# An attention kernel on one core: half-height products in pairs, a shared prologue, five score banks and a ring of three

## The chip, the cores and the metric

The kernel runs on one core of one Trainium2 chip. The metric is the time of one execution in microseconds, the median over three runs. A core has the engines PE (TensorE: matrix products, with PEld for its weight loads), ACT (ScalarE), DVE (VectorE), POOL (GpSimd) and SP (SyncE, which here issues transfers). Each engine runs its own instructions in the order in which they are written, and waits on semaphores that the others raise.

## The reference

For a batch of 64 sequences of 128 tokens of width 128 the reference computes `x + tanh(g) * xattn(layernorm(x), ctx)` and adds to it a gated mixture of eight experts. `xattn` is two attention blocks, each followed by a small network of its own. The first, "a1", attends from the tokens to themselves with a mask; the second, "a2", attends from the tokens to a context of 77 rows of width 64:

```
q = einsum('bsc,hcd->bhsd', ln(x), wq); k, v = the same of ln(y) with wk, wv    # 16 heads of 32
a = softmax(q k^T * 32**-0.5);  a1 only: a = a * mask
x_out = x + (a v) @ li1_w + li1_b
out = x_out + gelu(ln(x_out) @ li2_w + li2_b) @ li3_w + li3_b
```

All data is fp32.

## The kernel before, in words

The program runs in stages with a barrier between them: `prepare` (loads, folding of the norm weights into wq, wk, wv), `attention` for a1, the small network of a1, `attention` for a2, the small network of a2, and the experts. The change touches `prepare` a little and rewrites `attention`.

`attention` works on 16 groups of four sequences. A group has four **periods**, one for each chunk `c` of four heads; period `n = 4g + c`. In a period these pieces of work follow one another:

- `scores` (PE, L422): 16 products of 32 rows, four heads side by side on the array, into four score banks `ps_s`.
- `maxima` (DVE, L677): the row maxima, one instruction for each head.
- `exps` (ACT, L578): for each head four exponentials with their row sums, then one increment of `exped`.
- `turn` (PE, L430): the four transposes of one head's exponentials, called t0 to t3, which DVE takes out (`take_turned`, L686 in a1, L690 in a2).
- `reciprocals` (DVE), `widen` (POOL, L843), `turn_rden` (PE, L438, "rd") and `take_rden` (ACT, L586) bring the denominators into the transposed form; `values` (PE, L448, "o") multiplies by the values, and `normalise` (DVE, L704) takes it out.
- `project_out` (PE, L456, "l") and `residual` (DVE) are the output projection of the group before.
- For the group after, one chunk each of the value, query and key products: `make_v` (L399), `make_q` (L405), `make_k` (L408), taken out by DVE (v) and ACT (q, k). At c = 0 the normed tokens of that group are transposed first (`turn_z`, in a2 `turn_y` too) and taken out by ACT.

PE's row in a period is t3 of period n-1, rd, (z, y), l, o, t0, v, t1, q, t2, k, and then the scores of period n+1. All but the scores go through a **ring** of PSUM banks: a piece takes the next bank, and PE waits until what lay in it has been taken out. The scores of a period wait until all four heads of the period before have been through `exps`:

```
pe.wait_ge(q_done, n + 1)
pe.wait_ge(k_done, n + 1)
if due(n * HPC):
    pe.wait_ge(exped, n * HPC)
```

ACT's row in a period is exps of head 0, the denominators of n-1, (z, y), exps of heads 1 to 3, q, k.

The norms of a group are made by DVE (`first_stats`, `first_aggr`, `second_stats`, ...) and POOL (`first_norm`, `affine`, `residuals`, `second_norm`; `scaled` at L783 subtracts the mean and multiplies by the inverse deviation) two groups ahead; those of groups 0 and 1 are made in a **prologue**, before the first period. In a2 the context has 64 channels, so that the key and value products have 64 rows and use half of the array's height.

Of the kernel before, what the change touches and what calls it, by code (L numbers as in the profile page):

```python
# [83 lines left out]
def prepare(nc, d, w):  # L84

    with ExitStack() as ctx:
# [8 lines left out]
        for a, _, cy in blocks:  # L95
            vecs[a] = dict(xg=sb(a + "_xg", [C, 1]), xb=sb(a + "_xb", [C, 1]), yg=sb(a + "_yg", [cy, 1]),
                           yb=sb(a + "_yb", [cy, 1]), g3=sb(a + "_g3", [C, 1]), b3=sb(a + "_b3", [C, 1]),
                           li2b=sb(a + "_li2b", [P, FC]))
# [9 lines left out]
        def load_block(eng, a):  # L108

            v, aw = vecs[a], w.attn[a]  # L110
            for dst, src in ((aw.wq, a + "_wq"), (aw.wk, a + "_wk"), (aw.wv, a + "_wv"), (aw.li2, a + "_li2_w"),
                             (v["li2b"], a + "_li2_b")):
                eng.dma_start(dst[:, :], d[src]).then_inc(loaded[a], 16)
            for dst, name in (("xg", "lnx_g"), ("xb", "lnx_b"), ("yg", "lny_g"), ("yb", "lny_b"),
                              ("g3", "ln3_g"), ("b3", "ln3_b")):
                eng.dma_start(v[dst][:, :], d[f"{a}_{name}"].rearrange("(p o) -> p o", o=1)).then_inc(loaded[a], 16)
            n_load[a] = 16 * 11

        @block.sync
        def _(sp):  # L120
            load_block(sp, "a1")
# [23 lines left out]
        def _(pool):  # L145
            load_block(pool, "a2")
# [24 lines left out]
        def _(pe):  # L171

            for a, _, cy in blocks:
                v, aw = vecs[a], w.attn[a]
                pe.wait_ge(loaded[a], n_load[a])
                for c in range(HC):
                    hd = slice(c * P, (c + 1) * P)
                    nc.tensor.matmul(ps_cols[a][:, c:c + 1], aw.wq[:, hd], v["xb"][:, :], start=True, stop=True)
                    nc.tensor.matmul(ps_cols[a][:, HC + c:HC + c + 1], aw.wk[:, hd], v["yb"][:, :],
# [4 lines left out]
                nc.tensor.matmul(ps_v[a][:, :], v["yb"][:, :].to_broadcast([cy, P]), aw.wv[:, :],  # L184
# [22 lines left out]
def attention(nc, d, w, name):  # L207
# [6 lines left out]
    NB = 4  # L214
    uses = []
    for c in range(HC):
        uses += [("t3", c), ("rd", c)]
        if c == 0:
            uses += [("z", 0), (None if self_attn else "y", 0)]
        uses += [("l", c), ("o", c), ("t0", c), ("b", c), ("t1", c), ("q", c), ("t2", c), ("k", c)]  # L220
    assert len(uses) * 2 % NB == 0

    with ExitStack() as ctx:
# [23 lines left out]
        st = sb("st", [P, BG, 6])  # L247
        mv = sb("mv", [P, BG, 2])
        veps = sb("veps", [P, BG])
        rstd = sb("rstd", [P, BG])  # L250
        st2 = sb("st2", [P, BG, 6])
        mv2 = sb("mv2", [P, BG, 2])
        veps2 = sb("veps2", [P, BG])
        rstd2 = sb("rstd2", [P, BG])
        z = sb("z", [P, BG, C])
        zT = sb("zT", [C, TOK])
        yT = sb("yT", [cy, BG * keys]) if not self_attn else zT
# [12 lines left out]
        ps_s = [ps(f"ps_s{j}") for j in range(HPC)]  # L270
# [24 lines left out]
        def index(what, c):  # L295
            return uses.index((what, c))

        def present(g, what, c):

            if what is None:  # L300
                return False
            if not isinstance(g, int):
                return True
            if what in ("rd", "t3", "o"):
                return g > 0 or c > 0
            if what == "l":
                return g > 1 or (g == 1 and c > 0)
            if what in ("z", "y", "b", "q", "k"):
                return g + 1 < G
            return g < G  # L310

        def bank_of(what, c, p):

            return ring[(p * len(uses) + index(what, c)) % NB]

        def emptied(g, what, c):

            n = g * HC + c
            if what == "rd":
                return norm_done, n  # L320
            if what == "t3":
                return turned_out, n * HPC
            if what in ("t0", "t1", "t2"):
                return turned_out, n * HPC + int(what[1]) + 1
            if what == "o":
                return oT_done, n
            if what == "l":
                return xo_done, (g - 1) * BG + c
            if what == "z":
                return zT_done, g + 2  # L330
            if what == "y":
                return yT_done, g + 2
            return {"q": q_done, "k": k_done, "b": v_done}[what], (g + 1) * HC + c + 1

        def wait_for_bank(pe, g, what, c):

            at = index(what, c)
            while True:
                at -= NB
                group = g  # L340
                i = at
                while i < 0:
                    i += len(uses)
                    group = group - 1
                if isinstance(group, int) and group < 0:
                    return
                if present(group, *uses[i]):
                    s, count = emptied(group, *uses[i])
                    if due(count):
                        pe.wait_ge(s, count)  # L350
                    return
# [28 lines left out]
        def _(pe):  # L380

            def turn_z(g, bank):

                pe.wait_ge(z_done, g + 1)
                for b in range(BG):
# [3 lines left out]
            def turn_y(g, bank):  # L389
                pe.wait_ge(y_done, g + 1)  # L390
                for b2 in range(BG // 2):
# [4 lines left out]
            def make_v(g, b, bank):  # L396
                if b == 0:
                    pe.wait_ge(zT_done if self_attn else yT_done, g + 1)
                nc.tensor.matmul(bank[0:keys, :], yT[:, bcols(b, keys)], aw.wv[:, :],  # L399
                                 start=True, stop=True).then_inc(v_mm, 1)  # L400

            def make_q(g, c, bank):
                if c == 0:
                    pe.wait_ge(zT_done, g + 1)
                nc.tensor.matmul(bank[:, :], aw.wq[:, bcols(c)], zT[:, :], start=True, stop=True).then_inc(q_mm, 1)  # L405

            def make_k(g, c, bank):
                nc.tensor.matmul(bank[:, 0:BG * keys], aw.wk[:, bcols(c)], yT[:, :],  # L408
                                 start=True, stop=True).then_inc(k_mm, 1)

            def scores(g, c, p):

                n = g * HC + c
                pe.wait_ge(q_done, n + 1)
                pe.wait_ge(k_done, n + 1)

                if due(n * HPC):
                    pe.wait_ge(exped, n * HPC)
                for b in range(BG):
                    for j in range(HPC):  # L420
                        rows = slice(j * HEAD_D, (j + 1) * HEAD_D)
                        last = nc.tensor.matmul(ps_s[j][:, bcols(b, keys)], q[p][rows, c, bcols(b)],  # L422
# [3 lines left out]
            def turn(n, j, bank):  # L426

                pe.wait_ge(exped, n * HPC + j + 1)
                for b in range(BG):
# [3 lines left out]
            def turn_rden(n, bank):  # L433

                pe.wait_ge(widened, n + 1)
                for b in range(BG):
# [4 lines left out]
            def values(n, c, p, bank):  # L441

                pe.wait_ge(turned_out, (n + 1) * HPC)
                for b in range(BG):
# [7 lines left out]
            def project_out(g, b, p, bank):  # L452
# [1313 lines left out]
```

## Time and profile before

| | us |
|---|---|
| median of three runs | 1993.61 (1991.55 to 1999.49) |
| the profiled execution | 1993.18 |
| its span | 1991.5 |
| attention of a1 (first statistics to last projection) | about 36 to 642 |
| attention of a2 | about 789 to 1376 |
| mean granted PE clock over the span | 0.938 of 2.4 GHz |

The page lists the busy time of each engine: PE 1709.8 us (86% of the span), DVE 1346.3, ACT 1277.3, POOL 834.5. These are averages over stages with different limits; the rows below look into the two attention stages, the only ones whose work changes after `prepare`.

### The profile page before, as it was taken

The page shows a single profiled execution, that of the slowest core. Times are in us where ns is not written, and L with a number is a line of the kernel's source. Part 1 is how long each engine was busy: PE and PEld are TensorE (multiplying, and loading weights), DVE is VectorE, ACT ScalarE, POOL GpSimd, SP SyncE. Part 2 cuts the span into 40 slices and gives each one's busy share as a digit, 9 for nine tenths or more (in the row PEclk, how much of TensorE's full clock was granted, in tenths as well). Part 3 has the DMA queues.
Part 4 walks back from the last instruction along what each step waited for, and adds up shares of the span by engine and source line. Part 5 has one row for each costly group of instructions (what it writes and reads, how often), then busy time and mean ns, then how long its engine had stood idle before and what let it go on. Part 6 is the DMA issues. An engine that isn't in the chain of part 4 may idle for free. (4 is left out here: it accounts for less than half of the span.)

```text
span 1991.5 us, 51143 instructions
## 1 busy us (share of the span) xinstructions
PE 1709.8 (86%) x17080; PEld 1285.9 (65%) x17080; DVE 1346.3 (68%) x3698; ACT 1277.3 (64%) x5559; POOL 834.5 (42%) x923
## 2 busy tenths in 40 slices
PE   2699999999996996799999999997998059999970
PEld 2366666666665664367676666675776049999970
DVE  1388888888886675377777777776676525676651
ACT  0488888888885442388888888884554037666650
POOL 4444354444411467333232323211222277775526
PEclk9899999999998998599999999998999569999995
DMA  3000000005200000000000000003100023434332
GB/s 85 12 7 13 7 9 10 7 13 160 60 2 2 1 1 4 4 3 5 4 5 4 5 4 5 2 2 94 41 27 22 19 84 117 120 113 123 103 86 80
DMA packets 111280, 72.96 MB, mean 37 GB/s; under 512 B 18208, under 2 KB 104224, under 8 KB 111072
## 3 DMA queue, kind: packets, MB, share of 16 engines
q1 hardware_dynamic: 97552, 46.92, 8.3%
q0 software_dynamic: 9824, 21.78, 3.8%
q8 instruction: 119, 1.95, 0.4%
q10 hardware_dynamic: 3696, 1.58, 0.3%
q14 instruction: 89, 0.73, 0.1%
HBM read 36.68 MB, written 33.55 MB: 35 GB/s over the span
## 5 line engine op out<-in xcount | busy, mean ns | idle before, releaser
L578 ACT ACTIVATE a_e<-a_ps_s,a_nmax 128x128 f32<-128x128 f32 (+1 forms) x2048 | 679.2, 387 | 149.9 <-DVE a_nmax L677 149.5
L578 ACT ACTIVATION_READ_ACCUMULATOR a_e<-a_ps_s,a_nmax 128x1 f32 x2048 | 506.2, 247 | 0.0
L430 PEld LDWEIGHTS a_ring<-ident,a_e 128*128 128x128 f32 (+1 forms) x2048 | 227.3, 145 | 214.1 <-issue 175.7
L677 DVE TENSOR_REDUCE a_nmax<-a_ps_s 128x4 f32<-128x512 f32 (+1 forms) x512 | 274.0, 576 | 132.0 <-PE a_ps_s L422 132.0
L430 PE MATMUL a_ring<-ident,a_e 128*128 128x128 f32 (+1 forms) x2048 | 331.5, 285 | 9.9 <-ACT a_e L578 5.2
L843 POOL COPY a_rden_wide<-a_rden 128x512 f32<-128x512 f32 x128 | 78.0, 610 | 459.1 <-DVE a_rden L696 459.0
L1587 ACT ACTIVATE moe_h<-moe_ps_h,moe_w 128x128 f32<-128x128 f32 x640 | 183.1, 369 | 100.4 <-PE moe_ps_h L1541 96.2
L690 DVE COPY a_eT<-a_ring 77x512 f32<-77x512 f32 x256 | 174.2, 681 | 38.8 <-PE a_ring L430 33.1
L686 DVE TENSOR_TENSOR a_eT<-a_ring,later 128x512 f32<-128x512 f32 x256 | 173.6, 683 | 28.9 <-PE a_ring L430 28.8
L422 PEld LDWEIGHTS a_ps_s<-a_k,a_q 32*128 32x128 f32 x4096 | 127.9, 188 | 79.1 <-issue 43.0
L1541 PE MATMUL moe_ps_h<-moe_xT,moe_w 128*128 128x128 f32 x1280 | 171.3, 277 | 6.1 <-ACT moe_xT L1577 4.7
L1464 POOL DMA_INDIRECT moe_back<-y_slots,slot x128 | 126.5, 988 | 104.3 <-DVE xr L1647 63.8
L1553 PE MATMUL moe_ps_y<-moe_w,moe_h 128*128 128x128 f32 x1280 | 169.6, 276 | 0.3 <-ACT moe_h L1587 0.3
L1541 PEld LDWEIGHTS moe_ps_h<-moe_xT,moe_w 128*128 128x128 f32 x1280 | 157.2, 193 | 7.3 <-ACT moe_xT L1577 5.7
L1450 POOL DMA_INDIRECT x_slots<-xo,slot x128 | 129.0, 1008 | 73.5 <-issue 38.4
L1553 PEld LDWEIGHTS moe_ps_y<-moe_w,moe_h 128*128 128x128 f32 x1280 | 156.4, 193 | 0.5 <-ACT moe_h L1587 0.5
L422 PE MATMUL a_ps_s<-a_k,a_q 32*128 32x128 f32 (+1 forms) x4096 | 149.5, 282 | 5.6 <-ACT a_e L578 4.0
L456 PE MATMUL a_ring<-a_li,a_oT 128*128 128x128 f32 x1024 | 139.0, 280 | 7.1 <-DVE a_eT L690 4.7
L448 PE MATMUL a_ring<-a_eT,a_v 128*32 128x128 f32 (+1 forms) x4096 | 139.4, 277 | 4.7 <-ACT a_norm L586 1.9
L405 PE MATMUL a_ring<-a_zT,a_wq 128*128 128x512 f32 x256 | 136.8, 617 | 0.0
L456 PEld LDWEIGHTS a_ring<-a_li,a_oT 128*128 128x128 f32 x1024 | 125.5, 194 | 12.7 <-DVE a_eT L690 6.8
L1616 DVE COPY moe_w<-w 128x516 f32 x160 | 70.8, 443 | 80.4 <-issue 63.1
(186 smaller groups left out, 3009.0 us busy)
## 6 DMA issues: line engine op xcount, KB each, us to landing
x_slots<-zeros SPq DMA_DIRECT2D x4, 2560.0 KB, 20.6
moe_x<-x_slots SPq DMA_DIRECT2D x160, 64.0 KB
y_slots<-moe_y SPq DMA_DIRECT2D x160, 64.0 KB
a_xin<-in_x SPq DMA_DIRECT2D x16, 256.0 KB, 2.8
a2m_xin<-in_x SPq DMA_DIRECT2D x16, 256.0 KB, 3.0
out<-xr POOLq DMA_DIRECT2D x8, 512.0 KB, 4.7
w<-in_W SPq DMA_DIRECT2D x1, 2048.0 KB
w<-in_W SPq DMA_DIRECT2D x8, 256.0 KB
```

The lines of the kernel that those rows point to most:

```text
L405: nc.tensor.matmul(bank[:, :], aw.wq[:, bcols(c)], zT[:, :], start=True, stop=True).then_inc(q_mm, 1)
L422: last = nc.tensor.matmul(ps_s[j][:, bcols(b, keys)], q[p][rows, c, bcols(b)], k[p][rows, c, bcols(b, keys)], start=True, stop=True)
L430: last = nc.tensor.transpose(bank[0:keys, bcols(b)], e[:, j, b, :], w.ident[:, :])
L448: last = nc.tensor.matmul(bank[rows, bcols(b)], v[p][:, b, h * HEAD_D:(h + 1) * HEAD_D], eT[:, c % 2 * HPC + j, bcols(b)], start=True, sto ...
L456: last = nc.tensor.matmul(bank[:, 0:C], oT[p][:, c, bcols(b)], aw.li1[:, c, :], start=(c == 0), stop=(c == HC - 1))
L578: last = nc.scalar.activation(e[:, j, b, :], ps_s[j][:, bcols(b, keys)], ACT.Exp, bias=nmax[:, j, b:b + 1], accum_out=den[:, c * HPC + j, ...
L677: nc.vector.tensor_reduce(nmax[:, j, :], s, axis=AX.X, op=ALU.max, negate=True).then_inc(maxed, 1)
L686: nc.vector.tensor_tensor(dst.rearrange("t (b s) -> t b s", s=SEQ), bank[:, :].rearrange("t (b s) -> t b s", s=SEQ), over_batches(w.later[ ...
L690: nc.vector.tensor_copy(dst, bank[0:keys, :]).then_inc(turned_out, 1)
L1541: last = nc.tensor.matmul(ps_h[p][:, f * P:(f + 1) * P], w1[k][:, f * P:(f + 1) * P], xT[p][:, :], start=True, stop=True)
L1553: last = nc.tensor.matmul(ps_y[k][:, 0:C], h[p][:, f, :], w2[k][:, f * C:(f + 1) * C], start=(f == 0), stop=(f == FC - 1))
L1587: last = nc.scalar.activation(h[p][:, f, :], ps_h[p][:, f * P:(f + 1) * P], ACT.Relu, bias=w1[k][:, FF + f:FF + f + 1])
```

## The change

- In a2 the weights wk, wv (and the norm weight of the context) are loaded twice, into partitions 0 to 63 and 64 to 127. The transposed context `yT` keeps two sequences above one another, [128, 2*77] where it was [64, 4*77], and ACT takes it out in one instruction where there were two. A value product of sequence b and one of sequence b+1 use the two halves of the array and different banks; both stand in periods c = 0 and 2, and none in 1 and 3. The key products of two chunks are four products of 64 rows and 154 columns, two on each half; they stand in periods c = 1 and 3. ACT takes a pair of key chunks out with four instructions of 154 columns instead of two of 308.
- The score banks become five, used in turn, and the ring has three banks. The scores of period n+1 wait for the first three heads of period n instead of all four.
- PE's row: l stands ahead of rd, and the scores of n+1 stand ahead of the key piece. DVE takes the second maxima ahead of t3, and the statistics stand elsewhere in its row.
- The prologue: the statistics and scales have two buffers; DVE, not POOL, norms group 0 while POOL norms group 1; only the first query and key products precede the first scores, and the value products follow.

```
-                v["yg"] ... [cy, 1]; wk, wv [cy, 512]
+            for half in range(P // cy):
+                rows = slice(half * cy, (half + 1) * cy)
+                for dst, src in ((aw.wk, d[a + "_wk"]), (aw.wv, d[a + "_wv"]), (v["yg"], ...lny_g...)):
+                    eng.dma_start(dst[rows, :], src).then_inc(loaded[a], 16)
...
-    NB = 4
+    SB = 5
+    NB = 8 - SB
+    halves = not self_attn
...
+        def score_bank(n, j):
+            return ps_s[(n * HPC + j) % SB]
...
+        def take(pe, what, g, i=0):
+            if len(taken) >= NB:
+                signal, count = emptied(*taken[-NB])
+                pe.wait_ge(signal, count)
+            bank_of[what, g, i] = ring[len(taken) % NB]
...
+                    for half in range(2):
+                        bank = take(pe, "v", g, b + half)
+                        rows = slice(half * cy, (half + 1) * cy)
+                        nc.tensor.matmul(bank[0:keys, :], yT[rows, bcols(b // 2, keys)], aw.wv[rows, :], ...)
...
+                    banks = [take(pe, "k", g, c - 1 + half) for half in range(2)]
+                    for i in range(2):
+                        for half in range(2):
+                            rows = slice(half * cy, (half + 1) * cy)
+                            product = nc.tensor.matmul(banks[half][:, bcols(i, 2 * keys)],
+                                                       aw.wk[rows, bcols(c - 1 + i)], yT[rows, :], ...)
...
-                if due(n * HPC):
-                    pe.wait_ge(exped, n * HPC)
+                if n > 0:
+                    pe.wait_ge(exped, (n + 1) * HPC - SB)
...
+                    for half in range(2):
+                        act.wait_ge(k_mm, g * HC + c + half)
+                        for i in range(2):
+                            last = nc.scalar.activation(dst, src, ACT.Identity, bias=aw.bk[:, cc:cc + 1])
+                        last.then_inc(k_done, 1)
...
+            first_power(0)
+            if self_attn:
+                first_power(1)
+                first_norm(1)
+                second_power(0)
+                residuals(0)
+                affine(1)
+                second_power(1)
+                second_norm(1)
```

PE in a2, most of one period of the first group (which has no output projection yet), before: a row is a line, an operation, out<-in, the result's size and how often it repeats (`a_ring<-a_wv,a_yT` is a value product, `a_ring<-a_yT,a_wk` a key product, `a_ps_s` the scores, `a_e` the exponentials to be turned).

```order
L448 MATMUL a_ring<-a_eT,a_v 32x128 x16
L430 MATMUL a_ring<-ident,a_e 77x128 x4
L399 MATMUL a_ring<-a_wv,a_yT 77x512
L430 MATMUL a_ring<-ident,a_e 77x128 x4
L405 MATMUL a_ring<-a_zT,a_wq 128x512
L430 MATMUL a_ring<-ident,a_e 77x128 x4
L408 MATMUL a_ring<-a_yT,a_wk 128x308
L422 MATMUL a_ps_s<-a_k,a_q 128x77 x16
L430 MATMUL a_ring<-ident,a_e 77x128 x4
```

The same engine and group now, from the values at the head of period 1 to the key-free period 2 behind it:

```order
L446 MATMUL a_ring<-a_eT,a_v 32x128 x16
L422 MATMUL a_ring<-ident,a_e 77x128 x8
L383 MATMUL a_ring<-a_zT,a_wq 128x512
L422 MATMUL a_ring<-ident,a_e 77x128 x4
L413 MATMUL a_ps_s<-a_k,a_q 128x77 x16
L397 MATMUL a_ring<-a_yT,a_wk 128x154 x4
L422 MATMUL a_ring<-ident,a_e 77x128 x4
L431 MATMUL a_ring<-ident,a_rden_wide 128x128 x4
L446 MATMUL a_ring<-a_eT,a_v 32x128 x16
L422 MATMUL a_ring<-ident,a_e 77x128 x4
L376 MATMUL a_ring<-a_wv,a_yT 77x512 x2
L422 MATMUL a_ring<-ident,a_e 77x128 x4
```

The odd period has no value product and four half-width key products behind the scores; the even one has two value products and no key product.

PE in a1 from the start of the stage to the second scores, before:

```order
L386 MATMUL a_ring<-ident,a_z 128x128 x4
L399 MATMUL a_ring<-a_wv,a_zT 128x512
L405 MATMUL a_ring<-a_zT,a_wq 128x512
L408 MATMUL a_ring<-a_zT,a_wk 128x512
L422 MATMUL a_ps_s<-a_k,a_q 128x128 x16
L399 MATMUL a_ring<-a_wv,a_zT 128x512
L405 MATMUL a_ring<-a_zT,a_wq 128x512
L408 MATMUL a_ring<-a_zT,a_wk 128x512
```

and now:

```order
L352 MATMUL a_ring<-ident,a_z 128x128 x4
L383 MATMUL a_ring<-a_zT,a_wq 128x512
L388 MATMUL a_ring<-a_zT,a_wk 128x512
L413 MATMUL a_ps_s<-a_k,a_q 128x128 x16
L368 MATMUL a_ring<-a_wv,a_zT 128x512 x2
L383 MATMUL a_ring<-a_zT,a_wq 128x512
L388 MATMUL a_ring<-a_zT,a_wk 128x512
```

The first value product has moved behind the first scores. DVE in the same prologue now, where it ran only the statistics of group 0 (L627 to L668) ahead of the four value evictions (L672) before:

```order
L629 BN_STATS a_st<-a_xin 128x6 x4
L639 BN_AGGR a_mv<-a_st 128x2 x4
L643 TENSOR_SCALAR a_veps<-a_mv 128x4
L674 TENSOR_SCALAR a_z<-a_xin,a_mv,a_rstd 128x128 x4
L771 TENSOR_TENSOR a_x<-a_z,ln_g 128x512
L774 TENSOR_TENSOR a_x<-a_x,ln_b 128x512
L656 BN_STATS a_st<-a_x 128x6 x4
L666 BN_AGGR a_mv<-a_st 128x2 x4
L669 TENSOR_SCALAR a_veps<-a_mv 128x4
L674 TENSOR_SCALAR a_z<-a_x,a_mv,a_rstd 128x128 x4
L683 TENSOR_TENSOR a_v<-a_ring,a_bv 128x512 x2
```

The two norms of group 0 (L674) and the scale and shift (L771, L774) have come to DVE from POOL, and the second statistics of group 1 follow the first two value evictions.

## Rows read from the trace of the kernel before

**Rows 1.** Stretches: us, PE, PEld, DVE, ACT, POOL busy (x), PEclk, DMA, GB/s.

```profile
300.00:334.46 34.46, 33.89 (x405) 23.25 (x400) 28.61 (x68) 29.99 (x142) 15.62 (x19) 1.00 0.03 10
900.00:933.99 33.99, 33.62 (x401) 23.64 (x399) 26.36 (x68) 27.71 (x145) 11.00 (x15) 1.00 0.02 4
68.50:82.50 14.00, 0.00 (x0) 0.00 (x0) 6.12 (x22) 1.78 (x9) 13.31 (x15) 0.57 0.07 20
800.30:824.00 23.70, 22.63 (x56) 7.49 (x56) 5.52 (x24) 4.58 (x9) 1.32 (x2) 0.50 0.01 2
```

**Rows 2.** Timeline of PE, a1: start us, length, line, operation, shapes, count, idle before.

```profile
307.68 1.08 PE L448 MATMUL a_ring<-a_eT,a_v 128*32 128x128 f32 x32
...
312.98 1.17 PE L422 MATMUL a_ps_s<-a_k,a_q 32*128 32x128 f32 x32
...
321.30 1.17 PE L422 MATMUL a_ps_s<-a_k,a_q 32*128 32x128 f32 x32
...
323.63 0.63 PE L438 MATMUL a_ring<-ident,a_rden_wide 128*128 128x128 f32 x4 [0.57 <-POOL a_rden_wide L843]
...
325.74 1.08 PE L448 MATMUL a_ring<-a_eT,a_v 128*32 128x128 f32 x32
...
330.80 1.17 PE L422 MATMUL a_ps_s<-a_k,a_q 32*128 32x128 f32 x32
```

**Rows 3.** Timeline of ACT, a1, the same columns.

```profile
304.85 0.80 ACT L569 ACTIVATE a_k<-a_ring,a_bk 128x512 f32<-128x512 f32 x1
306.62 0.37 ACT L578 ACTIVATE a_e<-a_ps_s,a_nmax 128x128 f32<-128x128 f32 x1 [0.97 <-DVE a_nmax L677]
...
308.01 0.60 ACT L586 ACTIVATE a_norm<-a_ring 128x512 f32<-128x512 f32 x1
308.49 0.39 ACT L578 ACTIVATE a_e<-a_ps_s,a_nmax 128x128 f32<-128x128 f32 x1
```

**Rows 4.** Timeline of PE in the middle of a2.

```profile
1185.54 1.13 PE L422 MATMUL a_ps_s<-a_k,a_q 32*128 32x77 f32 x32
...
1190.12 1.08 PE L399 MATMUL a_ring<-a_wv,a_yT 64*77 64x512 f32 x2
1191.13 0.66 PE L430 MATMUL a_ring<-ident,a_e 128*77 128x128 f32 x4
...
1193.03 0.78 PE L408 MATMUL a_ring<-a_yT,a_wk 64*128 64x308 f32 x2
1193.74 1.13 PE L422 MATMUL a_ps_s<-a_k,a_q 32*128 32x77 f32 x32
1194.80 0.66 PE L430 MATMUL a_ring<-ident,a_e 128*77 128x128 f32 x4
```

**Rows 5.** Timeline of all engines, the prologue of a1.

```profile
37.88 1.04 POOL L790 TENSOR_TENSOR a_rstd<-a_veps,minus_half 128x4 f32<-128x4 f32 x1 [27.49 <-DVE a_veps L642]
39.03 3.13 POOL L783 TENSOR_SCALAR a_xhat<-a_xin,a_mv,a_rstd 128x128 f32<-128x128 f32 x4
...
51.83 1.11 PE L386 MATMUL a_ring<-ident,a_z 128*128 128x128 f32 x4 [21.69 <-POOL a_z L783]
...
58.96 1.17 PE L422 MATMUL a_ps_s<-a_k,a_q 32*128 32x128 f32 x32 [0.87 <-ACT a_k L569]
...
90.02 1.17 PE L422 MATMUL a_ps_s<-a_k,a_q 32*128 32x128 f32 x32
```

**Rows 6.** Timeline of PE, the prologue of a2.

```profile
794.47 1.11 PE L386 MATMUL a_ring<-ident,a_z 128*128 128x128 f32 x4 [16.70 <-POOL a_z L783]
...
806.38 2.01 PE L422 MATMUL a_ps_s<-a_k,a_q 32*128 32x77 f32 x32 [0.70 <-ACT a_k L569]
...
839.19 1.13 PE L422 MATMUL a_ps_s<-a_k,a_q 32*128 32x77 f32 x32
```

**Rows 7.** Groups by line and shape: count, busy us, mean ns, idle before.

```profile
L1126 DVE TENSOR_SCALAR a1m_yhat<-a1m_y,a1m_mv,a1m_rstd 128x128 f32<-128x128 f32 x64 | 21.6, 396 | 4.8 <-POOL a1m_rstd L1198 4.8
...
L578 ACT ACT_TABLE_LOAD x1 | 1.3, 1283 | 0.0
```

More of the change, by code:

```diff
@@ L536, in _, with project_late, period @@
-            pe.wait_ge(xo_done, (G - 1) * BG)
+            def project_late(g, c):
+                if c == 0 and g >= 2:
+                    project_out(g - 2, BG - 1)
+                elif c > 0 and g >= 1:
+                    project_out(g - 1, c - 1)
+            def period(g, c):
+                n = g * HC + c
+                late = n > 0
+                ahead = g + 1 < G
+                if late:
+                    turn(n - 1, 3)
+                project_late(g, c)
+                if late:
+                    turn_rden(n - 1)
+                if c == 0 and ahead:
+                    turn_z(g + 1)
+                    if not self_attn:
+                        turn_y(g + 1)
+                if late:
+                    values(n - 1)
+                turn(n, 0)
+                if ahead:
+                    make_v(g + 1, c)
+                turn(n, 1)
+                if ahead:
+                    make_q(g + 1, c)
+                turn(n, 2)
+                if n + 1 < G * HC:
+                    scores(n + 1)
+                if ahead:
+                    make_k(g + 1, c)
@@ new lines, in _ @@
+            turn_z(0)
+            if not self_attn:
+                turn_y(0)
+            make_q(0, 0)
+            if halves:
+                make_k(0, 1)
+            else:
+                make_k(0, 0)
+            scores(0)
+            make_v(0, 0)
+            make_v(0, 1)
+            make_q(0, 1)
+            if not halves:
+                make_k(0, 1)
+            make_v(0, 2)
+            make_v(0, 3)
+            make_q(0, 2)
+            if not halves:
+                make_k(0, 2)
@@ L604, in body @@
[L604 to L615 removed]
+                ahead = g + 1 < G
+                exps(n, 0)
+                if n > 0:
+                    take_rden(n - 1)
@@ new lines, in period @@
+                if c == 0 and ahead:
+                    take_z(g + 1)
+                    if not self_attn:
+                        take_y(g + 1)
+                exps(n, 1)
+                exps(n, 2)
+                exps(n, 3)
+                if ahead:
+                    take_q(g + 1, c)
+                    take_k(g + 1, c)
+            take_z(0)
+            if not self_attn:
+                take_y(0)
+            take_q(0, 0)
+            if halves:
+                take_k(0, 1)
+            else:
+                take_k(0, 0)
@@ new lines, in normed, with take_v @@
+            def normed(dst, src, mean, scale, parts, signal):
+                for b in range(BG):
+                    last = nc.vector.tensor_scalar(dst[:, b, :], src(b), mean[0:parts, b, 0:1], scale[0:parts, b:b + 1],
+                                                   ALU.subtract, ALU.mult)
+                last.then_inc(signal, 1)
+            def take_v(g, b):
+                if halves and b % 2 == 1:
+                    return
+                for bb in range(b, b + 2) if halves else (b,):
+                    dve.wait_ge(v_mm, g * BG + bb + 1)
+                    nc.vector.tensor_tensor(v[g % 2][:, bb, :], bank_of["v", g, bb][0:keys, :], aw.bv[0:keys, :],
+                                            ALU.add).then_inc(v_done, 1)
@@ L766, in _ @@
+            take_v(0, 0)
+            if not halves:
+                take_v(0, 1)
+            if self_attn:
+                second_stats(1)
+                second_aggr(1)
+            take_v(0, 2)
+            if not halves:
+                take_v(0, 3)
+            for g in range(G):
+                for c in range(HC):
+                    period(g, c)
             n = G * HC
-            reciprocals(n - 1, HC - 1)
-            take_turned(n - 1, HC - 1, 3, bank_of("t3", 0, 0))
-            residual(G - 2, 3, bank_of("l", 0, 0))
```

578 lines of the change are left out of this document (261 added, 317 removed).

## The prediction

> **What bounds the kernel now.** I read the clock and busy time by stretches first, then PE's timeline in both attention stages, then ACT's, then the two prologues.
>
> In the middle of a1 PE is busy 33.89 of 34.46 us, in a2 33.62 of 33.99, both at a granted clock of 1.00 [rows 1]. That looks like a PE bound in both. PE's timeline says otherwise for a1. From the start of `values` to the next scores PE takes 5.30 us in an ordinary period (307.68 to 312.98), but 5.06 in the period behind a group change (325.74 to 330.80), with the same pieces [rows 2]. The 0.24 us are waits too short to be shown as idle. So PE's own work in an a1 period is some 8.08 us, and the period is 8.32 (312.98 to 321.30). What fills it is a loop: scores, first maxima, 16 exponentials with the denominators between them, and back, because the scores wait for all four heads. ACT shows the loop's other side: four exponentials take 1.39 us (306.62 to 308.01), the denominators 0.48 more (to 308.49), so a period's share is 4 x 1.39 + 0.48 = 6.04; and ACT sits idle 0.97 us for the first maxima [rows 3]. The period at a group change takes 9.50 us (321.30 to 330.80), with 0.57 idle before rd, which waits for POOL [rows 2]. A group is 3 x 8.32 + 9.50 = 34.46.
>
> In a2 ACT is busy only 27.71 us of a group [rows 1] and PE really is the bound: its pieces follow without idle, 8.20 us a period (1185.54 to 1193.74). In it a value product takes 1.01 us (1190.12 to 1191.13), a key product 0.71 (1193.03 to 1193.74), the scores 1.06 [rows 4]. Both products use half of the array's rows. A group is 33.99, so its group change costs 33.99 - 4 x 8.20 = 1.2 us more.
>
> The prologues are the second thing to see. In a1 the first scores begin at 58.96 and the second only at 90.02 [rows 5], in a2 at 806.38 and 839.19 [rows 6]; an ordinary distance is 8.3. PE stands still for the whole of 68.5 to 82.5 while POOL is busy 13.31 of those 14.00 us [rows 1].
>
> **The change part by part.**
>
> *Prologue of a1.* Before, POOL raises the first power from 37.88 in 1.04 us, norms group 0 in 3.13 us, and does the same again, and PE gets the tokens at 51.83 [rows 5]. Now DVE norms: four pieces of 396 ns [rows 7], 1.6 us, say up to 2.1 beside POOL. From 38.92 that gives about 41, and the scale and shift, two passes on DVE, bring it to about 42 to 42.5. But POOL's row has the norm of group 1 ahead of the second power, and that norm waits for DVE's scale: 42 + 3.13 + 1.04 = 46.2, then DVE's 2.1: 48.3. So the tokens come 3.5 us earlier. One value product (1 to 2 us; the clock has not yet risen) leaves the path to the first scores: 58.96 - 3.5 - 1.2 = 54.3.
>
> From there to the second scores stand 1.17 us of scores, ten products of 512 columns (at 0.9, below the 1.01 of rows 4, which contains a change of the array's shape), the last key eviction (0.80 [rows 3]), three heads of exponentials, the copy of group 1's transposed tokens (0.5, as the denominators' 0.48), and t2 with its hand-overs (0.9): 1.2 + 9.0 + 0.8 + 3 x 1.39 + 0.5 + 0.9 = 16.6, so 70.9. Group 1's norm is now ready by about 64 and no longer waited for. What was 90.02 becomes about 71: **-19 us**. Bounds: -16 (POOL and DVE slow each other) and -21.
>
> *Periods of a1.* The scores now need three heads, so ACT's fourth head (1.39) runs beside them; but the key piece stands behind the scores, and its eviction stands on ACT ahead of the next exponentials. The old loop leaves 8.32 - 6.04 - 1.17 = 1.1 us for the first maxima and three hand-overs. The new one has scores 1.17, key product 0.95, a hand-over and the eviction 0.8 to 1.0, three heads and the denominators 3 x 1.39 + 0.48 = 4.65, and t2 with two hand-overs, for which I take 0.8 of that 1.1: 8.4 to 8.6. PE's 8.08 is the floor and 8.6 the other end. I take 8.32, no change, which lies between. At the group change l comes before rd and covers the 0.57 us, so 9.50 becomes about 8.95. Thirteen such groups: 13 x -0.55 = **-7 us**. In the last group there is no q and no k, and the fourth head drops out of the loop: three periods, about a microsecond each, **-3 us**.
>
> *Ring of three.* A piece now waits for the bank of the third piece before it. In a1 the banks that ACT empties late are q and k: t3 waits for q, which is out one head and 0.6 us after the scores may start, hidden under scores and key product (2.1 us); rd waits for k, out about 3.0 us behind the scores' start, when PE has still t3 and l ahead of rd, some 3.5. Nothing; if these covers fail, it is the 8.6 of the upper end.
>
> *Periods of a2.* Even periods lose the key product (-0.71), and the value product becomes two. If the halves overlap, the pair takes 1.01 plus what the second half waits for its bank: that bank held the values, which DVE takes out in one instruction of 512 columns (0.60 on ACT [rows 3], 0.8 with its hand-overs), while the first half starts one head's transposes, some 0.55, behind them: 0.2 to 0.3. PE's sum is 8.20 - 0.71 + 0.25 = 7.75. Odd periods lose the value product (-1.01) and one change of array shape (0.1), and the key pair, 4 x 154 columns on two halves, takes the 0.71 of one: 7.1. The key piece now leads into the even period: its four evictions (154 columns each; 512 take 0.80 [rows 3], so an estimate of 0.3) hold ACT back until 1.06 + 0.70 + 0.2 + 1.2 = 3.15 after the scores' start, and three heads of 1.2 (ACT's 27.71 us of a group [rows 1] less some 8.5 of copies, over 16), the denominators' 0.5 and 0.8 for t2 and hand-overs follow: 8.1. So an even period is 8.1 to 8.5, an odd one 6.9 to 7.1: 2 x (8.25 + 7.0) + 1.2 = 31.7, and I add 0.6 for evictions that PE meets in the shorter ring: 32.3 for 33.99. Thirteen groups at -1.7: **-22 us**. First and last group, with shorter rows: **-2 us**.
>
> The pair's overlap is what the trace of a2 does not show. Bounds: a1's scores, 16 products of 32 rows and 128 columns, take 1.17 us in 32 instructions [rows 2]; at the value product's 1.01 us for 512 columns [rows 4] their 2048 columns would take 4.04 in a row, so they lie 3.5 deep on the array. This is the nearest row, and full overlap of two is my value. The other end is none: then the value pair takes 1.9, the key pair 1.2, and a group stays near 34.
>
> The Trainium skill, "TensorE: Matmul & The Clock Gate", Part 3 (Packing small matmuls), says that products start in program order and that only weight loads are pulled ahead. By that rule the second pass of an fp32 product would hold up the other half's first pass, and a pair would take three quarters; the sum would be 1934 rather than 1925. The rows of the scores speak against it: 3.5 deep is more than two.
>
> *Prologue of a2.* The clock is 0.50 from 800.3 to 824 [rows 1], and the first scores take 2.01 us for 1.13 [rows 6]: every product costs double. The context's norm no longer queues behind POOL's token norm (3.13 us, as in a1 [rows 5]) and one value product (2 us) leaves the path: the first scores come at about 801.3, some 5 earlier. Then, at half clock, scores 2.0, two value pairs 2 x 2.0, three queries 3 x 2.0 and a key pair 1.4, 13.4 in all; evictions 1.5; the load of the exponential's table 1.28 [rows 7]; three heads and two copies 4.5; t2 and what PE still does slowly 1 to 3: 823 to 825 for 839.19. **-15 us**; bounds -11 and -19.
>
> *At nothing:* the twice-loaded weights (three more issues of POOL before the bias products of a2, which stand behind those of a1 on PE) and the second statistics buffers. If POOL's loads came last, it would be 2 us.
>
> **Sum:** -19 - 7 - 3 - 22 - 2 - 15 = -68, from the profiled execution's own 1993.18 (0.4 below the median 1993.61): **1925 us**.
>
> **The rivals.**
>
> 1. *The halves overlap by a quarter only* (program order). For: the order in which the halves are written, one product with both passes and then the other. Against: the scores. The a2 periods then give -1.1 a group, -14, and the prologue -14: 1934.
> 2. *No overlap*; the change to pairs does nothing. For: no half-height pair in the trace. The a2 periods give nothing, its prologue -12; a1 is left: 1950.
> 3. *The loop through the key eviction is longer than the old one.* For: ACT's row has q and k ahead of the exponentials, and 8.4 to 8.6 is above 8.32. At 8.65 in 52 periods: +17, 1942. From 8.85 it eats the whole of a1's gain.
> 4. *PE's floor holds in a1.* If ACT is out of the loop, 8.08: 39 x -0.24 = -9, 1916.
> 5. *Slower: the clock falls in a2.* With the ring of three PE pauses in every odd period, and the clock was 0.50 for 23.7 us in which PE was busy 22.63 with half-height products [rows 1]. Against: the same products stand in every period of the middle of a2, at 1.00. Price: a period at half clock is about 14 us for 7.5, +6.5; at 11 such periods the gain is gone, at 13 it is slower by over 0.5%, and 25 of the 64 would give 2090.
>
> **How the numbers follow.** My forecast, within about 8 us, 55%; rival 1 15%; rival 2 8%; rival 3 9%; rival 4 8%; rival 5 3%; the rest unknown, of both signs. Without the two unlikely ends, 1908 (rival 4 with the prologues' best ends) to 1950 (rival 2) holds a little over 8 in 10. A change of 0.5%, 10 us, is about what a measurement of this kernel can tell from none; all cases but 5 and a part of the unknown lie below 1983: faster 0.93, same 0.03, slower 0.04.
>
> **What would show it.** Right: the second scores of a1 at about 71 and of a2 at about 824; no long stretch without PE before them; a1's ordinary periods at 8.2 to 8.4 with 8.9 at the group change; in a2 periods that alternate between about 7 and 8.3; the two value products of a pair starting within 0.4 us of each other; ACT's idle before the first maxima gone in a1 and in its place a wait for the key product. Wrong: value products of a pair 0.5 or 0.9 us apart (rivals 1, 2), idle of PE or ACT for k in every a1 period with a length above 8.5 (rival 3), a clock below 1.00 in the middle of a2 (rival 5).

## The result, and the profile after

| | median us (runs) | ratio to before, 95% interval |
|---|---|---|
| before | 1992.77 (1991.55 to 1999.49, 4 runs) | |
| after | 1939.1 (1935.5 to 1941.88, 4 runs) | 0.9723 (0.9694 to 0.9752) |

Faster, and inside the range, but 14 us above the forecast, where the main case was given 8. The profiled execution took 1937.03 us (span 1935.3, before 1991.5). The starts of the scores on PE's timeline cut both spans into the same pieces:

| piece of the span | before | after | change | forecast |
|---|---|---|---|---|
| a1: start to the second scores | 90.02 | 75.21 | -14.8 | -19 |
| a1: second scores to the last group's first | 506.9 | 497.5 | -9.4 | -7 |
| a1: last group | 25.8 | 23.0 | -2.8 | -3 |
| last scores of a1 to the second scores of a2 | 216.5 | 193.8 | -22.7 | -15 |
| a2: second scores to the last scores | 520.2 | 515.2 | -5.0 | -24 |
| the rest | 632.1 | 630.5 | -1.6 | 0 |

So a2's periods missed by 19 us and the prologue of a1 by 4, and the prologue of a2 and a1's periods gave 10 of them back: that the total lies inside the range is in part luck. Stretches of after, one group of a1 and one of a2, then two pieces of a2's prologue; columns as in [rows 1]:

```profile
302.56:336.36 33.80, 33.70 (x397) 23.50 (x396) 29.79 (x66) 29.92 (x143) 15.63 (x18) 1.00 0.03 10
1013.84:1047.56 33.72, 32.02 (x407) 23.61 (x407) 26.38 (x67) 27.79 (x148) 11.02 (x15) 1.00 0.02 5
768.00:774.00 6.00, 4.60 (x44) 2.74 (x44) 2.30 (x18) 2.21 (x6) 4.50 (x6) 0.70 0.06 13
774.00:777.00 3.00, 3.00 (x16) 0.94 (x11) 1.28 (x2) 0.69 (x1) 3.00 (x6) 1.00 0.00 0
```

In a2 PE's busy time fell from 33.62 to 32.02 us a group, as the pairs promise, but the group only from 33.99 to 33.72 [rows 1]. PE's timeline in a2 shows why (the counterpart of [rows 4]):

```profile
997.70 1.13 PE L413 MATMUL a_ps_s<-a_k,a_q 32*128 32x77 f32 x32
998.93 0.80 PE L397 MATMUL a_ring<-a_yT,a_wk 64*128 64x154 f32 x8
999.65 0.66 PE L422 MATMUL a_ring<-ident,a_e 128*77 128x128 f32 x4
1000.54 1.13 PE L455 MATMUL a_ring<-a_li,a_oT 128*128 128x128 f32 x8 [0.22 <-ACT a_k L561]
...
1003.64 1.44 PE L376 MATMUL a_ring<-a_wv,a_yT 64*77 64x512 f32 x4
1005.01 0.66 PE L422 MATMUL a_ring<-ident,a_e 128*77 128x128 f32 x4
1005.50 1.12 PE L383 MATMUL a_ring<-a_zT,a_wq 128*128 128x512 f32 x2
1006.46 0.60 PE L422 MATMUL a_ring<-ident,a_e 128*77 128x128 f32 x4
1006.99 1.13 PE L413 MATMUL a_ps_s<-a_k,a_q 32*128 32x77 f32 x32
...
1013.84 1.13 PE L413 MATMUL a_ps_s<-a_k,a_q 32*128 32x77 f32 x32
```

The distances between scores alternate: 9.29 (997.70 to 1006.99), then 6.85. Key pair and value pair both lie in the long one, because the key pair now stands behind the scores. Counted from start to start, and without the waits ahead of the keys (0.17) and of l (0.36), PE's pieces there are 1.06 (scores), 0.72 (keys), 0.53, 0.96, 0.53, 1.01, 0.60, 1.37 (value pair, 1003.64 to 1005.01), 0.49, 0.96 and 0.53: 8.76 of 9.29. ACT's timeline in the same stretch:

```profile
999.72 1.23 ACT L561 ACTIVATE a_k<-a_ring,a_bk 128x154 f32<-128x154 f32 x4 [0.94 <-PE a_ring L397]
1000.82 0.34 ACT L571 ACTIVATE a_e<-a_ps_s,a_nmax 128x77 f32<-128x77 f32 x1
...
1004.73 0.37 ACT L571 ACTIVATE a_e<-a_ps_s,a_nmax 128x77 f32<-128x77 f32 x1
...
1008.70 0.33 ACT L571 ACTIVATE a_e<-a_ps_s,a_nmax 128x77 f32<-128x77 f32 x1 [1.36 <-DVE a_nmax L689]
```

ACT waits 0.94 us for the key pair and spends 1.1 on its four evictions before the first exponential, so two readings were open: PE's own pieces, or the loop through ACT. The trace already speaks for PE: the last exponential of the third head, the one that the next scores need, begins at 1004.73 and is through by 1005.2, and PE comes to that head's transposes only at 1006.46. In a1 ACT's old wait for the first maxima (0.97 [rows 3]) has become one for the key product, and the period 8.32 [rows 2] is 8.27:

```profile
319.83 1.17 PE L413 MATMUL a_ps_s<-a_k,a_q 32*128 32x128 f32 x32
320.94 1.13 PE L388 MATMUL a_ring<-a_zT,a_wk 128*128 128x512 f32 x2
...
328.10 1.17 PE L413 MATMUL a_ps_s<-a_k,a_q 32*128 32x128 f32 x32
```

```profile
322.10 0.69 ACT L551 ACTIVATE a_k<-a_ring,a_bk 128x512 f32<-128x512 f32 x1 [1.00 <-PE a_ring L388]
```

The prologues, all engines (the counterpart of [rows 5, 6]); the norm of the tokens on DVE, 1.6 to 2.1 us in the forecast, took 3.28 while POOL added beside it:

```profile
47.24 1.25 POOL L859 TENSOR_TENSOR xo<-a_x,a_li1b 128x512 f32<-128x512 f32 x1
47.30 3.28 DVE L674 TENSOR_SCALAR a_z<-a_x,a_mv,a_rstd 128x128 f32<-128x128 f32 x4 [2.52 <-POOL a_rstd L869]
48.47 1.25 POOL L862 TENSOR_TENSOR xr<-a_x,a_li3b 128x512 f32<-128x512 f32 x1
50.63 1.11 PE L352 MATMUL a_ring<-ident,a_z 128*128 128x128 f32 x4 [18.73 <-DVE a_z L674]
...
57.08 2.10 PE L413 MATMUL a_ps_s<-a_k,a_q 32*128 32x128 f32 x32 [0.87 <-ACT a_k L551]
...
75.21 1.18 PE L413 MATMUL a_ps_s<-a_k,a_q 32*128 32x128 f32 x32
...
765.91 1.11 PE L352 MATMUL a_ring<-ident,a_z 128*128 128x128 f32 x4 [15.20 <-DVE a_z L674]
...
773.02 1.13 PE L413 MATMUL a_ps_s<-a_k,a_q 32*128 32x77 f32 x32 [1.40 <-ACT a_k L561]
774.08 1.09 PE L376 MATMUL a_ring<-a_wv,a_yT 64*77 64x512 f32 x4
775.10 1.13 PE L383 MATMUL a_ring<-a_zT,a_wq 128*128 128x512 f32 x2
...
789.55 1.13 PE L413 MATMUL a_ps_s<-a_k,a_q 32*128 32x77 f32 x32
```

### The profile page after: what moved, and what is told of

It is laid out like the page before. It is cut to its first block and busy times, and to the rows that moved or that the text cites. A ratio compares the mean times of both kernels' runs of the same rounds, so it can differ in the third digit from the quotient of the medians.

```text
span 1935.3 us, 51531 instructions
## 1 busy us (share of the span) xinstructions
PE 1667.1 (86%) x17208; PEld 1280.6 (66%) x17208; DVE 1370.4 (71%) x3716; ACT 1276.5 (66%) x5607; POOL 821.7 (42%) x908
```

## The experiments

Theory: between two scores with both pairs PE itself is the limit. Rival: the key evictions on ACT are. All kernels are after's with the edit named. The a2 distances are medians from the scores of periods 0, 1, 2, 3 to the next.

| kernel | median us | ratio (95%) | a1 group | a2 distances | a2 group |
|---|---|---|---|---|---|
| before | | | 34.46 | 9.40 8.20 8.20 8.20 | 33.99 |
| after | 1939.1 | 0.972 (0.969-0.975) | 33.80 | 10.36 7.22 9.29 6.85 | 33.72 |
| e1 | 1969.8 | 0.988 (0.986-0.990) | 33.80 | 11.28 7.22 10.32 6.85 | 35.67 |
| e2 | 1952.6 | 0.980 (0.977-0.982) | 33.84 | 8.75 9.80 8.07 7.94 | 34.55 |
| e3 | 1932.1 | 0.969 (0.967-0.971) | 33.80 | 9.01 8.40 7.94 8.05 | 33.39 |
| e4 | 1954.2 | 0.980 (0.978-0.981) | 33.84 | 9.05 8.54 8.20 8.20 | 33.98 |
| e5 | 1912.5 | 0.958 (0.955-0.960) | 33.84 | 8.19 8.67 7.51 7.51 | 31.89 |
| e6 | 1944.5 | 0.973 (0.971-0.976) | 34.26 | 10.37 7.23 9.29 6.86 | 33.75 |
| e7 | 1937.5 | 0.971 (0.968-0.973) | 33.80 | 10.37 7.22 9.29 6.85 | 33.73 |
| e8 | 2000.0 | 1.002 (1.000-1.003) | 37.20 | 9.33 8.25 8.66 7.51 | 33.76 |
| e9 | 1965.2 | 0.984 (0.980-0.987) | 35.97 | 10.37 7.22 9.29 6.85 | 33.73 |
| e10 | 1899.0 | 0.951 (0.948-0.955) | 33.84 | 8.19 7.51 7.51 7.51 | 30.73 |
| e11 | 1896.2 | 0.949 (0.945-0.953) | as e10 | as e10 | as e10 |
| e12 | 1959.9 | 0.983 (0.980-0.985) | as e10 | 9.33 8.22 8.22 8.22 | 33.99 |

**e1, key evictions later on ACT.**

```
                 exps(n, 0)
+                if halves and c % 2 == 0 and n > 0 and (n - 1) // HC + 1 < G:
+                    take_k((n - 1) // HC + 1, (c - 1) % HC)
...
                     take_q(g + 1, c)
-                    take_k(g + 1, c)
+                    if not halves:
+                        take_k(g + 1, c)
```

> In a2 ACT takes the key pair out behind the first head's exponentials of the next period instead of ahead of them; PE's row is unchanged. Theory PE: in the long (even) period, which holds the key pair and the value pair, PE's own pieces add up to 8.76 us, and ACT is not the limit. Then the exponentials start 1 us earlier for nothing, the projection l waits about 1.1 us longer for the first key half's bank, and an even period becomes 10.3 (c=2) and 11.3 (c=0): group 33.7 to about 35.8, total about 1970 us. Theory ACT: the four key evictions (1.1 us) ahead of head 0 set the period. Then an even period loses about 1 us: group 31.7, total about 1909 us.

1969.8 us, and 10.32 and 11.28: what theory PE said. The projection now waits for the key half's bank:

```profile
1012.05 1.78 PE L455 MATMUL a_ring<-a_li,a_oT 128*128 128x128 f32 x8 [1.25 <-ACT a_k L561]
```

(In this group the clock fell behind the wait, hence 1.78 for 1.13.) Starting the exponentials earlier is worth nothing there; the theory that ACT sets the long distance falls.

**e2, value pairs into the other distance.** PE's `make_v` and DVE's `take_v` get the same edit:

```
-                    make_v(g + 1, c)
+                    make_v(g + 1, c - 1 if halves else c)
```

> In a2 the value pairs move from periods 0 and 2 to periods 1 and 3, so that the distance between two scores holds either the value pair or the key pair and never both. Theory PE: the even distance 9.29 loses 1.37 and ends at 7.9, the odd one 6.85 (PE pieces 6.5) grows to 7.9; group 33.7 to 32.8 or 33.4, total 1925 to 1935 us. Theory ACT: the even distance stays near 9.3 because its loop through the key evictions is untouched, the odd one grows to 7.9; group about 35.7, total about 1970 us.

Three of the four distances fit theory PE (8.07 and 7.94 for 9.29 and 6.85), but the one behind the group change became 9.80, and the total is worse. PE waits there for POOL, which is still at the token norm. One such place, PE's timeline and then stretches as in [rows 1]:

```profile
1029.35 0.66 PE L431 MATMUL a_ring<-ident,a_rden_wide 128*128 128x128 f32 x4 [1.64 <-POOL a_rden_wide L890]
```

```profile
1027.50:1029.30 1.80, 0.21 (x2) 0.02 (x1) 1.31 (x4) 0.65 (x5) 1.80 (x3) 1.00 0.00 0
1029.30:1031.00 1.70, 1.65 (x37) 1.28 (x37) 0.00 (x0) 0.95 (x4) 0.00 (x0) 1.00 0.00 0
1031.00:1034.00 3.00, 3.00 (x12) 1.11 (x10) 1.47 (x3) 3.00 (x21) 0.00 (x0) 0.52 0.00 0
```

Here, and in one other group, the clock fell behind the wait and the distance took 11.05.

**e3, key pair into the short distance, taken out by DVE.** `take_k` of the pair moves from ACT to DVE, behind `take_v`, as `tensor_scalar` adds; on PE:

```
                     make_v(g + 1, c)
+                    if halves:
+                        make_k(g + 1, c)
...
-                if ahead:
+                if ahead and not halves:
                     make_k(g + 1, c)
```

> In a2 the key pair moves into the odd distance, to the place that the value pair has in the even one (between t0 and t1, ahead of the scores), and DVE takes it out instead of ACT. Theory PE: the even distance 9.29 loses the key pair's 0.72 and two short waits, 8.1; the odd one grows from 6.85 to 7.2; group about 32.2, total about 1916 us. Theory ACT: with 2 us of wait and evictions gone from ACT the even distance falls to about 7.3, the odd one stays 6.9; group about 30, total about 1882 us. If DVE becomes the limit (it gets 1.3 us more in each odd period), the odd distance goes to 8 and the total stays near 1935 us.

The long distance fell to 7.94 as theory PE has it (8.1), and not to 7.3. The short one missed: 8.05 for 7.2. PE waits there for a bank of the ring of three, 0.38 us for the second key half's and 0.3 ahead of the query product, which begins 0.79 behind the transposes instead of 0.5:

```profile
1008.03 0.80 PE L397 MATMUL a_ring<-a_yT,a_wk 64*128 64x154 f32 x8 [0.38 <-DVE a_oT L731]
1008.76 0.66 PE L422 MATMUL a_ring<-ident,a_e 128*77 128x128 f32 x4
1009.55 1.12 PE L383 MATMUL a_ring<-a_zT,a_wq 128*128 128x512 f32 x2
```

**e4, single products in a2**, one value and one key product in every period, in the new order (`yT` goes back to its old form with them; only the switch is shown):

```
-    halves = not self_attn
+    halves = False
```

> After's kernel with single half-height value and key products in every period of a2, as before the change, all else kept. If pairs shorten PE's sum and the loss is only that both stand in one distance: the group of a2 is 33.4 to 33.9 (now 33.72), and the difference in total, 3 to 8 us slower, comes from the prologue of a2, where value and key products cost twice as much; total 1942 to 1948 us. If pairs bring the body what they were meant to bring and something else takes it, the group goes to 35 or more, total 1960 us. If the half-height products hold the clock at 0.50 in the prologue of a2, as before the change, the second scores of a2 come 10 us or more later than now, total 1950 us or more.

The group is 33.98: as placed in after, the pairs are worth 0.26 us of it. The prologue missed the first expectation and met the third: first to second scores 28.89 for 16.53, at half clock throughout (stretches of e4):

```profile
766.00:772.00 6.00, 4.83 (x30) 2.47 (x30) 2.79 (x20) 1.94 (x5) 4.01 (x5) 0.50 0.06 13
772.00:796.00 24.00, 22.05 (x48) 7.65 (x44) 6.21 (x18) 9.17 (x31) 5.09 (x8) 0.50 0.01 3
```

**e5, e3 with four score banks and a ring of four in a2.**

```
-    SB = 5
+    SB = 5 if self_attn else 4
```

> As e3 (key pair in the odd distance, taken out by DVE), and in a2 four score banks and a ring of four instead of five and three; a1 is as after. Theory ring: in e3 PE waits 0.38 and 0.3 us in every odd distance for a bank of the short ring; with a fourth bank that goes, and waiting for all four heads costs nothing, since the loop scores, maxima, four heads, scores is about 7.1 us (1.7 to the first exponential, then 4 x 1.2 + 0.5). Then odd 7.2 to 7.4 and even 8.0; group 33.4 to about 32, total about 1911 us. Theory heads: the fourth head is needed off the loop in a2 as in a1; then the distances go to 8.3 or more, group 34 and above, total 1940 us or more.

31.89 and 1912.5 us: the ring of three was e3's limit. The value pair now takes 1.02 (1005.64 to 1006.66), as in the prologue, for 1.37.

**e6, a1's key product ahead of the scores again.**

```
+                if ahead and self_attn:
+                    make_k(g + 1, c)
                 if n + 1 < G * HC:
                     scores(n + 1)
-                if ahead:
+                if ahead and not self_attn:
                     make_k(g + 1, c)
```

> Only a1: the key product stands ahead of the scores again, as before the change; five score banks and three heads stay; a2 is as after. Theory key loop: a1's 8.27 us is the loop scores, key product, key eviction, three heads, t2; with the key product ahead of the scores its eviction is off that loop, and the period falls to PE's own sum, 8.08; group 33.8 to about 33.1, total about 1929 us. Rival: the product only adds its 0.95 us between t2 and the scores and the loop stays otherwise; period 8.6 to 9.2, total 1960 to 1990 us.

Neither: the ordinary period is 8.33, the one at the group change 9.28 for 8.84. The key eviction is off the loop and the period is no shorter. PE's pieces follow one another in both orders, but for 0.18 us in e6 ahead of the values:

```profile
326.52 1.08 PE L446 MATMUL a_ring<-a_eT,a_v 128*32 128x128 f32 x32 [0.18 <-DVE a_eT L700]
```

So relaxing that loop gains nothing, but as e6 has this wait of its own, it does not tell whether the loop or PE's row held 8.27 in after.

**e7, the prologues.** POOL makes group 0's second power ahead of group 1's norm, and its norm and adds wait for DVE's norm; POOL also issues the loads of a2 behind its fills.

```
                 first_power(1)
-                first_norm(1)
                 second_power(0)
+                pool.wait_ge(z_done, 1)
+                first_norm(1)
                 residuals(0)
```

> Only the prologues: POOL issues the loads of a2 behind its fills; POOL makes the second power of group 0 ahead of the norm of group 1; POOL's norm and adds wait until DVE's norm of group 0 is through, so that the two do not run side by side. If the three misses of the a1 prologue are what they look like (loads 1.7 us late, 1.5 us of the power behind POOL's norm, DVE's norm 3.28 us beside POOL's adds where it takes 1.11 alone), the first scores of a1 move from 57 to 51.5, those of a2 come 0.8 us earlier, and the total is about 1932 us. If DVE's 3.28 us are its own and not due to POOL, 53.5 and 1935 us. If the loads are slow for another reason, 1.7 us later in either case.

```profile
47.38 1.11 DVE L674 TENSOR_SCALAR a_z<-a_x,a_mv,a_rstd 128x128 f32<-128x128 f32 x4 [1.12 <-POOL a_rstd L869]
55.00 1.17 PE L413 MATMUL a_ps_s<-a_k,a_q 32*128 32x128 f32 x32 [0.87 <-ACT a_k L551]
```

The norm takes 1.11 us without POOL beside it: that cause is shown. The loads were not helped: PE's first product came at 18.44, after 17.09 in after and 15.34 before. Second scores of a1 at 70.99; a2's prologue got 3.3 us longer at the half clock, and the total hardly moved.

**e8, four score banks in both stages** (`SB = 4`): the scores wait for all four heads again.

> After's kernel with four score banks and a ring of four in both stages, so that scores wait for all four heads again; order unchanged. Theory: in a1 the fourth head comes back into the loop that also holds the key eviction, 2.9 us to the first exponential and 4 x 1.39 + 0.48: about 9.0 us a period, 45 us more in a1; in a2 PE's 8.76 stays the limit of the even distance and loses its short waits, the odd one is 7.1 at most: group 33.7 to about 33, 10 us less; total about 1975 us. Rival, that the order alone makes a1's gain: a1 stays at 8.3, total 1925 to 1935 us.

a1 as the theory has it, 9.18 a period (55 us more from the second scores on): with the key product behind the scores, the fifth score bank is what makes a1 faster. a2 missed: its short distances grew by as much as the long ones fell.

**e9, l behind rd in a1** (`project_late` behind `turn_rden`).

> After's kernel with l behind rd again in a1, as before the change; a2 as after. If l covers the wait for POOL at the group change, as the prediction has it, the period there goes from 8.84 to about 9.3 to 9.4 and the group from 33.8 to 34.3; 13 groups, 7 us more, total about 1946 us. If the key product, which now stands between the scores and t3, covers it already, rd waits 0.1 us at most, the group stays at 33.8 and the total near 1939 us.

2.17 us a group, four times the expected. The period at the group change goes from 8.84 to 9.51, the next one, in which rd waits 0.99 us for POOL, from 8.43 to 9.47, and the ordinary one from 8.27 to 8.50:

```profile
328.67 0.66 PE L431 MATMUL a_ring<-ident,a_rden_wide 128*128 128x128 f32 x4 [0.99 <-POOL a_rden_wide L893]
```

**e10, e5 with POOL's token norm of a2 one period later.**

```
-                    if c == 0:
+                    if c == (0 if self_attn else 1):
                         first_power(g + 2)
                         first_norm(g + 2)
```

> As e5 (key pair in the odd distance and out by DVE, four score banks and a ring of four in a2), and POOL makes the token norm of a2 in period 1, behind the widening of period 0's denominators, instead of in period 0 ahead of it. In e5 rd waits 0.94 us for POOL in each group change, where POOL has just spent 3.1 us on that norm, and the distance behind it is 8.67 instead of 7.51. If that wait is the cause, 8.67 becomes 7.5 to 7.6, the group 31.9 becomes about 30.8, and the total is about 1897 us. If something else sets that distance (the loop through DVE, whose row holds the statistics there), it stays at 8.3 or more and the total near 1910 us.

8.67 became 7.51, 1899.0 us: POOL's place in the row was the cause. This version is 40 us faster than after.

**e11, e10 with e7's order of POOL in the prologues and the second copies on SP's queue.**

> As e10, with e7's order of POOL in the prologues but the loads of a2 where they were, only the second copies of wk, wv and the norm weight on SP's queue behind a1's own loads. The first PE work of the program was at 15.34 us before the change and at 16.5 to 17.8 us in the kernels with the second copies on POOL's queue. If those copies are what delays a1's loads, it goes back to about 15.5, the first scores of a1 come at about 52 and the total is about 1892 us. If the delay is not in the queue but in the transfers themselves, it stays at 17 or goes to 18, the first scores come at 53.5 to 54.5, total about 1894 us. The prologue of a2 should not gain: in e7 its products began sooner and ran longer at the half clock.

PE's first product stayed at 16.97, the first scores came at 53.59: the queue of the second copies is not what delays the loads, and no run shows what does. 1896.2 us (1891.3 to 1899.7) is not told apart from e10.

**e12, e10 with e4's single products**, the key product behind the scores and taken out by ACT.

> As e10 (four score banks and a ring of four in a2, POOL's token norm in period 1), but with e4's single half-height products, one value and one key product in every period, the key product behind the scores and out by ACT. It sizes the pairs where both sides have their banks. If the pairs are worth what PE saves by them (per two periods a value product of 1.0 and a key product of 0.7 us, and some changes of the array's shape), the group is 4 x 8.1 to 8.2 + 0.7, about 33, against 30.73 in e10, and with 12 us of a2's prologue, as in e4, the total is 1940 to 1947 us. If the gain of e5 and e10 came from the banks, from DVE's share of the key evictions and from POOL's row alone, the group is 31 and the total 1910 to 1916 us, prologue included.

33.99 for 30.73: with their banks and places right, the pairs are worth 3.26 us a group, over ten times what they brought in after. It is PE's time that they save, as stretches of one group show (e10, then e12; columns as in [rows 1]), and not the move of the evictions from ACT to DVE:

```profile
1002.90:1033.63 30.73, 30.19 (x407) 23.00 (x407) 28.13 (x76) 25.46 (x139) 11.08 (x15) 1.00 0.02 5
```

```profile
1060.69:1094.68 33.99, 33.50 (x399) 23.53 (x399) 26.56 (x67) 27.44 (x144) 11.08 (x15) 1.00 0.02 4
```

The total was 13 us above the expected because the group is 33.99 and not about 33; the group change, at 9.33, is some 0.4 of that.

## Why the prediction was right or wrong, step by step

- **The halves overlap: right.** In after's prologue the pair takes 1.02 us (774.08 to 775.10), a single product 1.01 [rows 4]. In the loop the second half starts 0.36 behind the first, waiting for its bank (forecast 0.2 to 0.3), and the pair takes 1.37. The key pair takes 0.72. Rivals 1 and 2 fall, though the total lies close to rival 1's 1934. Each fp32 product is two passes in the trace; in the prologue the first passes of the two halves start at 774.082 and 774.089 and the second ones at 774.573 and 774.579. The Trainium skill ("TensorE: Matmul & The Clock Gate", Part 3) says that products start and end in program order. The trace agrees for whole products, but not for the prediction's estimate of three quarters of two, which applied that rule to the passes: both first passes start ahead of both second ones.
- **Periods of a2: the step that failed.** "PE's sum is 8.20 - 0.71 + 0.25 = 7.75" took the key product out of the even periods, but "The key piece now leads into the even period" holds for PE as for ACT: its 0.72 belongs to the same distance. With it, and with 1.37 for 1.26, that sum is 8.58, and PE's pieces add up to 8.76. Ring waits, 0.17 ahead of the keys and 0.36 ahead of l, make it 9.29 where 8.1 to 8.5 was forecast; the odd distances (6.85, 7.22) came about as forecast. Two long ones a group cost 2 x 1.0 us, of which the forecast's 0.6 for evictions covers a part. e1 shows that PE and not ACT is the limit, e3, e5 and e10 that the gain was there: 2 x (8.25 + 7.0) + 1.2 = 31.7 was forecast, and e10, with POOL's norm moved too, has 30.73.
- **Ring of three: nothing in a1, 0.6 us a group in a2, and too little there.** The waits ahead of the keys and of l come twice a group, 1.1 us, and the second half of each value pair waits 0.36; once the pairs are spread, the fourth bank is worth 1.5 us a group (e5 against e3).
- **Periods of a1: value right, reason half wrong.** -0.66 a group for -0.55, 8.27 for 8.32. But neither the 8.08 (e6 has 8.33 with the loop relaxed, 0.18 of it a wait for DVE) nor the loop's 8.4 to 8.6 is there. In after the third head's exponentials end at 327.4 and PE comes to t2 at 327.5: the two nearly tie, and which of them sets 8.27 stays open. And l does more than cover 0.57 us (e9).
- **Prologue of a1: -14.8 for -19, outside its bounds (-16 and -21).** The twice-loaded weights, set at nothing, go with first products 1.2 to 2.5 us later in all eleven profiles with after's loads (16.5 to 17.8 for 15.34). DVE's norm took 3.28 for at most 2.1 (e7). First to second scores 18.1 for 16.6; eight of the other kernels have 16.0, with first scores of 1.17 us where after's took 2.10, so 2 us of it are the moment at which the clock rises.
- **Prologue of a2: -22.7 for -15, mis-sized, outside its bounds (-11 and -19).** The forecast kept the clock at 0.50 to the end, as in [rows 1]. In after it rose 5.7 us after the first product (the 0.70 of 768 to 774 puts the rise at 771.6), fell for 3.4 us from 785.2, and the second scores came at 789.55. e4 says what did it: with the same norms on DVE and single products the clock stayed at 0.50, first to second scores took 12.4 us longer and 11 us of the gain are gone, the products that no longer overlap among them.
- **Rivals 3 to 5.** No a1 period above 8.5 but the group change, and none at 8.08; 1.00 in a2's middle. Rival 5's clock did fall in e1 and e2, behind longer waits.

## What to carry to other kernels

When a piece is moved past a marker, sum each engine between the same two markers again, with the moved piece on its new side; here 0.7 us on the wrong side of the scores, twice in each of 15 groups, is about what a2's periods missed. Pairing work makes it lumpy: spread the pairs over the loop, and give each half a bank that is free, before judging the pairing (0.26 us a group as placed in after, 3.26 in e10).

## What the runs showed of the hardware that was not expected

- **A half-filled array and the clock.** With single products of 64 rows PE ran at 0.50 (1.2 of 2.4 GHz) from 766 to 796 us, busy for 26.88 of 30.00 us (e4; e12 too stayed at 0.50 there), as before the change [rows 1]; with the same products in pairs the clock rose 5.7 us after the first product (after), 12 to 13 in e5 and e7. Full-height query products stood in both. What exactly decides is open.
- **DVE behind POOL.** The first of DVE's four norm pieces took 2.51 us, until POOL's two adds had ended, and the next ones 0.33 each; without the adds each took 0.34 (e7). The Trainium skill ("SBUF — State Buffer", Who interferes with whom) says that a VectorE instruction in a two-port mode and one of GpSimd contend for a shared port pair, and that the one which issues first holds it for its whole instruction while the other waits. The trace agrees for the first add, which began at 47.24, ahead of DVE's 47.30; the second began at 48.47, and DVE's piece waited for it too. Whether that piece ran in a two-port mode no run shows.
